# A layer norm over channels computed on transposed tokens instead of with products with constants

## What was changed

The input of the next element is transposed chunk by chunk, so that the tokens lie on the partitions (`tin`); VectorE sums over the channels; GpSimd subtracts the mean, squares, and after VectorE's second sum scales; eight transposes in three jobs (`tout`) turn the result back, and ScalarE applies the gain and offset of each channel while it moves it out. The q and k jobs move two steps back. The matrix `center`, the column `inv_c` and the diagonal products go.

```diff
-    [(2, "center0", "next"), (4, "center1", "next"), (8, "var", "next"), (12, "rstd0", "next"), (14, "rstd1", "next"),
-     (18, "q0", "next"), (20, "q1", "next"), (22, "k0", "next"), (24, "k1", "next"), (28, "v0", "next"), (30, "v1", "next"),
+    [(2, "tin0", "next"), (4, "tin1", "next"), (14, "tout0", "next"), (16, "tout1", "next"), (18, "tout2", "next"),
+     (20, "q0", "next"), (22, "q1", "next"), (24, "k0", "next"), (26, "k1", "next"), (28, "v0", "next"), (30, "v1", "next"),
...
+TOUT = ((0, 3), (3, 6), (6, NCH))
+
+BY_ACT = ("tin", "tout", "q", "k", "v", "turn", "shift")
...
                     if u == 0 and nxt and this:
-                        sp.wait_ge(s_xn, 2 * (i + 1))
+                        sp.wait_ge(s_xn, i + 1)
                         sp.dma_start(x_in[:, :], x_bcn[i + 1]).then_inc(s_xin, 16)
...
-                    for k in range(2):
-                        moved(pool, i, f"center{k}")
-                        pool.sem_inc(s_passed, 1)
-                        nc.gpsimd.tensor_tensor(half(sq, k), half(xm, k), half(xm, k), ALU.mult).then_inc(s_sq, 1)
-                    moved(pool, i, "var")
+
+                    xt, xt_sq = (t[:, :].rearrange("n (k c) -> n k c", c=P) for t in (xm, sq))
+
+                    def by_token(t):
+                        return t[:, :].unsqueeze(2).broadcast_to([P, NCH, P])
...
+                    wait_alone(pool, s_sums, 2 * b + 1)
+                    nc.gpsimd.tensor_scalar(sum8[:, :], sum8[:, :], -1.0 / P, 0.0, ALU.mult, ALU.add).then_inc(s_prep, 1)
+                    step(1)
+                    nc.gpsimd.tensor_tensor(xt, xt, by_token(sum8), ALU.add).then_inc(s_prep, 1)
+                    step(2)
+                    nc.gpsimd.tensor_tensor(xt_sq, xt, xt, ALU.mult).then_inc(s_prep, 1)
+                    wait_alone(pool, s_sums, 2 * b + 2)
+                    nc.gpsimd.tensor_scalar(var8[:, :], var8[:, :], 1.0 / P, LN_EPS, ALU.mult, ALU.add).then_inc(s_prep, 1)
+                    step(4)
                     nc.gpsimd.tensor_tensor(rstd8[:, :], var8[:, :], minus_half[:, :], ALU.pow).then_inc(s_prep, 1)
-                    wait_alone(pool, s_prep, PREP * b + 1)
-                    for k in range(NCH):
-                        ins = nc.gpsimd.tensor_scalar(diag[:, k, :], ident[:, :], rstd8[:, k:k + 1], 0.0, ALU.mult, ALU.add)
-                    ins.then_inc(s_diag, 1)
-                    for k in range(2):
-                        moved(pool, i, f"rstd{k}")
-                        pool.sem_inc(s_passed, 1)
-                        nc.gpsimd.tensor_scalar(half(xn, k), half(xm, k), g0[:, 0:1], b0[:, 0:1], ALU.mult, ALU.add).then_inc(s_xn, 1)
+                    step(5)
+                    nc.gpsimd.tensor_tensor(xt, xt, by_token(rstd8), ALU.mult).then_inc(s_xn, 1)
...
-                if kind == "center":
+                if kind == "tin":
                     ins = nc.scalar.activation(half(xm, k), bank, ACT.Copy)
+                elif kind == "tout":
+                    first, end = TOUT[k]
+                    ins = nc.scalar.activation(xn[:, first * P:end * P], bank[:, 0:(end - first) * P], ACT.Identity, scale=g0[:, 0:1], bias=b0[:, 0:1])
...
-                if name == "var":
-                    ins = nc.vector.tensor_scalar(var8[:, :], bank[:, 0:NCH], LN_EPS, None, ALU.add)
-                elif name.startswith("rstd"):
-                    ins = nc.vector.tensor_tensor(half(xm, k), half(xm, k), bank, ALU.mult)
-                elif name.startswith("proj"):
+                if name.startswith("proj"):
...
+                    if u == step_a("tin1") + 2 and nxt:
+                        moved(dve, i, "tin1")
+                        nc.vector.tensor_reduce(sum8[:, :], xm[:, :].rearrange("n (k c) -> n k c", c=P), AX_X, ALU.add).then_inc(s_sums, 1)
+                    if u == step_a("tin1") + 6 and nxt:
+                        dve.wait_ge(s_prep, PREP * (i + 1) + 3)
+                        nc.vector.tensor_reduce(var8[:, :], sq[:, :].rearrange("n (k c) -> n k c", c=P), AX_X, ALU.add).then_inc(s_sums, 1)
...
-                if kind == "center":
+                if kind == "tin":
                     if k == 0:
                         pe.wait_ge(s_xin, 16 * (i + 2))
-                    ins = nc.tensor.matmul(bank, center[:, :], half(x_in, k), start=True, stop=True)
-                elif kind == "var":
-                    pe.wait_ge(s_sq, 2 * (i + 2))
-                    for c in range(NCH):
-                        ins = nc.tensor.matmul(bank[:, c:c + 1], chunk(sq, c), inv_c[:, :], start=True, stop=True)
-                elif kind == "rstd":
+                    for c in range(4):
+                        ins = nc.tensor.transpose(bank[:, c * P:(c + 1) * P], chunk(x_in, 4 * k + c), ident[:, :])
+                elif kind == "tout":
                     if k == 0:
-                        pe.wait_ge(s_diag, i + 2)
-                    ins = nc.tensor.matmul(bank, ones[:, :], diag[:, 4 * k:4 * k + 4, :].rearrange("n k c -> n (k c)"), start=True, stop=True)
+                        pe.wait_ge(s_xn, i + 2)
+                    first, end = TOUT[k]
+                    for c in range(first, end):
+                        ins = nc.tensor.transpose(bank[:, (c - first) * P:(c - first + 1) * P], chunk(xm, c), ident[:, :])
                 elif kind in ("q", "k"):
-                    pe.wait_ge(s_xn, 2 * (i + 1) + k + 1)
+                    if name == "q0":
+                        moved(pe, i, "tout2")
                     ins = nc.tensor.matmul(bank, w0[:, "qk".index(kind), :], half(xn, k), start=True, stop=True)
```

More of the change, by code:

```diff
@@ L55 @@
     + [(at % STEPS, f"shift{p}", "this" if at >= 0 else "next") for p, at in enumerate(SHIFT_STEPS)])
-BY_ACT = ("center", "q", "k", "v", "turn", "shift")
+TOUT = ((0, 3), (3, 6), (6, NCH))
+BY_ACT = ("tin", "tout", "q", "k", "v", "turn", "shift")
 def kind_of(name):
@@ L176, in build @@
         ones = sb("ones", [P, P])
-        center = sb("center", [P, P])
         same_group = sb("same_group", [P, NGRP, G])
@@ L181, in build @@
         eps_eye = sb("eps_eye", [G, G])
-        inv_c = sb("inv_c", [P, 1])
         minus_half = sb("minus_half", [P, NCH])
@@ L225, in build @@
         sq = sb("sq", [P, N])
+        sum8 = sb("sum8", [P, NCH])
         var8 = sb("var8", [P, NCH])
@@ L319, in build @@
         s_dmoved = sem("job_moved_by_dve")
-        s_sq = sem("squares_ready")
         s_gram = sem("gram_folded")
-        s_diag = sem("diag_ready")
         s_prep = sem("prep_chain")
-        s_xn = sem("xn_ready")
+        s_xn = sem("tokens_normalised")
+        s_sums = sem("row_sums_ready")
         s_split = sem("split_ready")
@@ L371, in build @@
         s_bmoved = {bank: sem(f"job2_moved{bank}") for bank in range(2, 8)}
+        PREP = 7
         WLOADS = 16 * (4 + 2)
@@ L619, in _ @@
                                         pattern=[[rows, n_blocks], [0, n_out]], channel_multiplier=-1).then_inc(s_taps, 1)
-            PREP = 3
             def fill_values(p, b):
@@ L636, in iteration, with step @@
                     b = i + 1
-                    for k in range(2):
-                        moved(pool, i, f"center{k}")
-                        pool.sem_inc(s_passed, 1)
-                        nc.gpsimd.tensor_tensor(half(sq, k), half(xm, k), half(xm, k), ALU.mult).then_inc(s_sq, 1)
-                    moved(pool, i, "var")
-                    nc.gpsimd.tensor_tensor(rstd8[:, :], var8[:, :], minus_half[:, :], ALU.pow).then_inc(s_prep, 1)
-                    wait_alone(pool, s_prep, PREP * b + 1)
-                    for k in range(NCH):
-                        ins = nc.gpsimd.tensor_scalar(diag[:, k, :], ident[:, :], rstd8[:, k:k + 1], 0.0, ALU.mult, ALU.add)
-                    ins.then_inc(s_diag, 1)
-                    for k in range(2):
-                        moved(pool, i, f"rstd{k}")
-                        pool.sem_inc(s_passed, 1)
-                        nc.gpsimd.tensor_scalar(half(xn, k), half(xm, k), g0[:, 0:1], b0[:, 0:1], ALU.mult, ALU.add).then_inc(s_xn, 1)
+                    xt, xt_sq = (t[:, :].rearrange("n (k c) -> n k c", c=P) for t in (xm, sq))
+                    def by_token(t):
+                        return t[:, :].unsqueeze(2).broadcast_to([P, NCH, P])
+                    def step(k):
+                        pool.wait_ge(s_prep, PREP * b + k)
+                    wait_alone(pool, s_sums, 2 * b + 1)
[7 more added lines that the diff above has]
+                    step(4)
+                    nc.gpsimd.tensor_tensor(rstd8[:, :], var8[:, :], minus_half[:, :], ALU.pow).then_inc(s_prep, 1)
+                    step(5)
+                    nc.gpsimd.tensor_tensor(xt, xt, by_token(rstd8), ALU.mult).then_inc(s_xn, 1)
                 if last:
@@ L664, in iteration @@
                         nc.gpsimd.tensor_scalar(hi, f, 1.0, 0.0, ALU.mult, ALU.add).then_inc(s_prep, 1)
-                        pool.wait_ge(s_prep, PREP * b + 2 + t)
```

(13 more changed lines are left out.)

## The computation

```python
def _layernorm(x, g, b, eps=1e-05):
    mu = jnp.mean(x, axis=-1, keepdims=True)
    var = jnp.var(x, axis=-1, keepdims=True)
    return (x - mu) * jax.lax.rsqrt(var + eps) * g + b
...
x_flat = x.reshape(B, Cc, N).transpose(0, 2, 1)     # 16 x 1024 tokens x 128 channels
x_norm = _layernorm(x_flat, ln_g, ln_b)
qkv = x_norm @ qkv_w.T
...                                                 # 8 heads of 16, softmax attention, projection, residual
```

## The kernel as it stood

| what | before |
|---|---|
| time, median of 3 runs | 2767.63 us (2766.22 to 2771.08) |
| the profiled execution: its own time, its span | 2766.57 us, 2764.9 us |
| TensorE, VectorE, ScalarE, GpSimd busy | 92%, 67%, 60%, 20% of the span |
| maxima of the scores, VectorE (L945) | 1024 x 1223 ns, 1236.8 us |
| probabilities, ScalarE (L786) | 2048 x 599 ns, 1092.7 us |
| ScalarE's wait for the logits | 399.3 us |
| in 103 us from 879 us: TensorE, VectorE, ScalarE, GpSimd busy | 98.77, 83.79, 76.50, 20.18 us |
| the variance products of one element (L1090) | 16 in a block of 1.95 us |

### Its profile

The page is one execution under the profiler, slowest core; times in us unless marked ns, Lnnn a source line. Parts: engine busy times, 40 slices in busy tenths (PEclk is TensorE's granted clock), DMA queues, the critical chain, the costliest instruction groups (busy, mean ns, idle before and its releaser), DMA issues.

```text
span 2764.9 us, 48306 instructions
## 1 busy us (share of the span) xinstructions
PE 2538.8 (92%) x14090; PEld 1183.8 (43%) x14090; DVE 1863.1 (67%) x2162; ACT 1653.0 (60%) x3136; POOL 539.7 (20%) x629
## 2 busy tenths in 40 slices
PE   5999999999999999999999996699999999999994
PEld 2333333333333333333333332465555555555552
DVE  6788778778778878788778782255555555555552
ACT  1677777767777777677777675254434544444541
POOL 3211221221221221221220200022122221122220
PEclk7999999999999999999999998799999999999997
DMA  2133223223223223223223221012333323333323
GB/s 50 36 65 69 46 57 71 53 47 70 55 46 72 53 49 69 52 50 69 52 51 69 51 38 30 24 39 76 95 91 103 91 76 82 100 91 98 85 69 106
DMA packets 174897, 179.60 MB, mean 65 GB/s; under 512 B 36617, under 2 KB 137993, under 8 KB 174857
## 3 DMA queue, kind: packets, MB, share of 16 engines
q1 hardware_dynamic: 174856, 179.09, 28.6%
HBM read 67.81 MB, written 50.89 MB: 43 GB/s over the span
## 4 chain that ended last, share of the span: by engine, by line
PE 82%; ACT 6%; DVE 5%; issue 4%; DMA 1%; SPq 0%; POOL 0%; ACTq 0%; DVEq 0%; POOLq 0%
PE banks L1170 23%; PE banks L1182 19%; PE banks L1328 7%; PE banks L1315 6%; ACT probs L786 5%; PE banks L1339 3%; PE banks L1266 3%; PE banks L1097 2%; PE banks L1282 2%; PE banks L1298 2%; PE banks L1276 1%; PE banks L1094 1%; PE banks L1086 1%; PE banks L1107 1%; DVE a_w L1060 1%
## 5 line engine op out<-in xcount | busy, mean ns | idle before, releaser
L945 DVE TENSOR_REDUCE neg_max<-banks 128x1 f32<-128x1024 f32 x1024 | 1236.8, 1223 | 295.9 <-PE banks L1159 292.9
L786 ACT ACTIVATE probs<-banks 128x512 f32<-128x512 f32 x2048 | 1092.7, 599 | 402.3 <-PE banks L1170 399.3
L1170 PE MATMUL banks<-qs,ks 50*128 50x512 f32 x2048 | 789.8, 458 | 61.1 <-ACT probs L786 60.0
L1159 PE MATMUL banks<-ks,qs 48*128 48x512 f32 x2048 | 796.1, 465 | 14.1 <-DMA ks<-parts 10.5
L1170 PEld LDWEIGHTS banks<-qs,ks 50*128 50x128 f32 x2048 | 330.1, 188 | 742.9 <-ACT probs L786 427.9
L1182 PE MATMUL banks<-probs,v_ones 128*32 128x512 f32 x4096 | 561.4, 621 | 0.0
L1159 PEld LDWEIGHTS banks<-ks,qs 48*128 48x128 f32 x2048 | 333.9, 190 | 31.6 <-DVE neg_max L945 17.2
L1328 PE MATMUL banks<-probs,v_new 128*128 128x512 f32 x512 | 262.5, 611 | 0.0
L1315 PE MATMUL banks<-ks,qs 128*128 128x512 f32 x768 | 247.6, 434 | 3.3 <-DVE ks L1009 1.7
L1040 DVE TENSOR_REDUCE neg_max<-banks 128x1 f32<-128x1024 f32 x128 | 156.7, 1224 | 104.2 <-PE banks L1315 104.1
L1035 DVE COPY probs<-banks 128x512 f32<-128x512 f32 x128 | 88.5, 691 | 151.5 <-PE banks L1339 151.5
(11 more groups left out here) (175 smaller groups left out, 2533.8 us busy)
## 6 DMA issues: line engine op xcount, KB each, us to landing
qs<-parts SPq DMA_DIRECT2D x384, 64.0 KB, 2.3
ks<-parts SPq DMA_DIRECT2D x384, 64.0 KB, 2.3
up_dram<-centered SPq DMA_DIRECT2D x64, 256.0 KB, 3.2
z_h<-up_dram SPq DMA_DIRECT2D x64, 256.0 KB, 4.4
down_dram<-parts SPq DMA_DIRECT2D x128, 128.0 KB, 2.2
v_ones<-down_dram SPq DMA_DIRECT2D x32, 512.0 KB, 4.8
x_in<-in_x SPq DMA_DIRECT2D x16, 512.0 KB, 3.3
heads_out<-pv SPq DMA_DIRECT2D x256, 32.0 KB
```

The lines of the kernel that those rows point to most:

```text
L786: nc.scalar.activation(probs[:, g % RING, q, :], banks[:, ring_bank(i, j), :], ACT.Exp, scale=SCALE0).then_inc(s_exp, 1)
L945: nc.vector.tensor_reduce(neg_max[:, p % 2, j, c:c + 1], banks[:, 2 * j:2 * j + 2, :].rearrange("n a m -> n (a m)"), AX_X, ALU.max, negate ...
L1159: ins = nc.tensor.matmul(banks[:, 2 * (t % 2) + k, :], qs[r:r + KROWS, p, c * P:(c + 1) * P], ks[r:r + KROWS, p, k * HALF:(k + 1) * HALF], ...
L1170: nc.tensor.matmul(bank, ks[r:r + KROWS + 2, p, c * P:(c + 1) * P], qs[r:r + KROWS + 2, p, k * HALF:(k + 1) * HALF], start=True, stop=True ...
```

## Expected

TensorE's queue was taken to set the pace through the first stage, often waiting for ScalarE. Per element about 2.1 us removed minus 1.6 given back left 0.5 us, times 16, 8 us: 2760 us, range 2732 to 2788.

## Timing with the edit

Change in run time: +2.3%.

| | before | after |
|---|---|---|
| time, median of 4 runs | 2767.03 us (2766.22 to 2771.08) | 2831.53 us (2830.25 to 2834.61) |
| ratio of the times | | 1.0228, 95% interval 1.0215 to 1.0241 |
| span of the profiled execution | 2764.9 us | 2829.3 us |

The account below looks back on a forecast made before the run.

Parts of the forecast that it names:

- TensorE's queue sets the pace, and a job costs what it adds to its pair of steps: First stage: TensorE often waits for ScalarE's ring banks; two steps take 2.68 us jobless, 3.18 us with four transposes.
- the pair with the variance products: Layer norm on TensorE: two steps with 16 small variance products read at about 4.2 us; removing them saves 1.5 us.
- Moving the q and k jobs crowds one pair, and with the pairs around it that gives nothing back: TensorE: a projection sharing its pair with a shift job takes near 3.7 us; nothing given back with the pairs around it.
- VectorE's sums stall TensorE by 0.4 us each: Two VectorE sums over 1024 columns, sized like a 1.22 us maximum, against 0.23 us left free: 0.4 us stall each.
- GpSimd's chain holds up the first transpose by 0.8 us: Serial GpSimd power and scaling after the second sum, against some 4.5 us of TensorE's steps: 0.8 us of wait.
- the way to a slower end that was named: GpSimd takes 3 us per spread-operand operation, 2 us more per element, ending near 2790 us; slower overall given 0.30.
- The rest is worth 0.5 us for each element: Net per element: 2.1 us removed minus 1.6 us given back leaves 0.5 us, times 16, 8 us.
- the two centring pairs: Layer norm on TensorE: two centring products become transposes, 2 x (3.38 - 3.18) = 0.4 us saved per element.
- the moved jobs and transposes: Two inverse-deviation products and a free pair become three short-transpose pairs, 0 to 0.3 us less; moved projections give nothing back.

## Afterwards

### Why the prediction was wrong

The prediction was 2760 us, 0.3% faster; the kernel took 2831.5 us, outside its range and on the other side. The main cause is the shift row of the third pair of heads, which TensorE needs for the logits from step 32 on. The change moves the k jobs two steps later, GpSimd's split of k ends two steps later, SyncE waits for it with the loads of q and k, and the row stands behind these in SyncE's program order. TensorE stands idle for it for some 2.1 us at step 32 of each element, and in about half of the elements its clock is low behind that. With the load of the first stack one step later, and so behind the row, the changed kernel took 2785.1 us, 46 us less; with only the q and k jobs two steps later, the kernel before took 2852.1 us, and with the row first as well 2762.8 us. The second cause, 39 us, is VectorE and GpSimd in each other's way.

- *TensorE's queue sets the pace, and a job costs what it adds to its pair of steps.* Right at full clock, away from the two obstacles. A pair with four transposes takes 3.18 us in the trace after, as was read from the transposes already in the kernel, and the pair with the variance products took 4.19 us in undisturbed elements, where 4.2 was read.
- *Moving the q and k jobs crowds one pair, and with the pairs around it that gives nothing back.* This is the step that failed. On TensorE it is near enough: the crowded pair was forecast at 3.7 us and takes 3.90, and with the later jobs and the row first, but no transposed layer norm, an iteration at full clock takes 101.20 us where the kernel before takes 101.07. But the move was priced on TensorE alone. What hangs on the k job through GpSimd's split and SyncE's queue was put at nothing, with no reason given, and it cost 3.3 us at steps 32 to 36 in each element, 46 us in all.
- *VectorE's sums stall TensorE by 0.4 us each.* Low. Two steps without a job take 2.69 us; with the first sum in them (step 8) they take 3.39 us, 0.7 us more, and with the second (step 12, read where the overlap below is gone) 3.31 us, 0.6 us more. The sum itself was sized right, 1.21 us.
- *GpSimd's chain holds up the first transpose by 0.8 us.* The direction was right, the size high: the pair with the first transposes takes 3.52 us where the next one takes 3.18. The lengths were right or high (1.90 us where 2.1 was forecast), and spread operands cost nothing, so the way to a slower end that was named, 3 us for each, didn't come about.
- *Nothing was said of VectorE and GpSimd getting in each other's way.* A missing term: VectorE's subtraction of 16 columns took 1.87 us instead of 0.175 beside GpSimd's square, for each of 15 elements. With the row first and the square put behind that operation, the kernel took 2746.4 us, 39 us less than with the row first alone. The Trainium skill, "SBUF — State Buffer", section "SBUF: two separate sides", says that a VectorE operation with two SBUF inputs and a GpSimd operation that reads SBUF take one shared pair of ports by an exclusive lock, and that the later one blocks for the whole instruction. The trace agrees: begun 0.05 us after the square, the subtraction ended 0.02 us after it.
- *The rest is worth 0.5 us for each element.* Not borne out. With both obstacles gone the kernel took 2746.4 us, a ratio of 0.9910 and inside the predicted range, but for a reason that the prediction doesn't have. At full clock an iteration of it takes 101.27 us, and one of the kernel before 101.07 (101.27 in a second element, which waits 0.2 us for the shift row): the counted parts come to a loss of up to 0.2 us, not to a gain of 0.5. The two sums stall for 1.3 us instead of 0.8, the two centring pairs give 0.3 instead of 0.4, and the moved jobs and transposes cost some 0.2 us where 0 to 0.3 were to be won; the shorter wait for GpSimd makes up for a part. What gains is the clock: the kernel before loses 1.8 us to it in the mean iteration (102.88 us), and this one nothing (101.28). Why the lower clock no longer comes there, no run shows.

### What to carry to other kernels

When a job moves, follow its result to the last queue that waits for it, and look at what stands behind that wait in the same queue: a load that isn't urgent and isn't ready holds up a small one that is both. A table of the time for each pair of steps, before beside after, finds such a place at once, even where no instruction changed. Read it for single elements too: the mean mixes stops with the lower clock behind some of them, and here the whole gain of the best kernel is clock. Where work goes to GpSimd, look for VectorE operations on two SBUF tiles beside it, however small; a wait that orders the two can be cheaper than their overlap.

### What the runs showed of the hardware

The overlap of the two engines costs more than its own length. TensorE's idle time behind it is 0.86 us, but in the element shown the value block behind takes 1.94 us instead of 1.06, at the lower clock level. In the kernels with the row first, taking the overlap away took 10 of 11 low value blocks with it (counted without the last element, which has no next one), and the mean granted clock rose from 0.962 to 0.973. Eight elements kept the full clock with the overlap in place, so it doesn't bring the lower clock each time. The same holds for the stop of 2.1 us at step 32: a low value block followed it in 13 of 15 elements of the kernel with only the later jobs (a granted clock of 0.67 over 10 us in one of them) and in 7 of 15 of the changed kernel (1.00 in one of the others). What decides stays open.

A smaller overlap shows the same on a cast: VectorE's L956, 175 ns elsewhere, took 0.72 us at 972.60 us in the changed kernel, and ended at 973.32, 0.03 us after GpSimd's subtraction of the split (970.92 and 2.37 us). The maxima, reductions from PSUM, keep their 1.22 us in the presence of any of this.
